# Gate biases written into PSUM by ScalarE, dense products moved ahead of x's products, states written straight into the histories

### What does this kernel compute?

```python
# layer 0: an LSTM (H = D = 512), h0 = cond
a = x_t @ Wx + b + prev_h @ Wh
i, f, o = sigmoid(a[:, :H]), sigmoid(a[:, H:2*H]), sigmoid(a[:, 2*H:3*H])
g = tanh(a[:, 3*H:])
next_c = f * prev_c + i * g
next_h = o * tanh(next_c)
# layer 1: 16-tap convolution of cond with x, projections, a linear scan over time, y @ Wo + bo
# layer 2: x @ (base_layer + low-rank part made from cond)
# layer 3: a gated recurrence over z = the sum so far, h0 = cond
gate = sigmoid(h @ Wh.T + z_t @ Wz.T + b)
h_new = tanh(h * (1 - alpha) + gate * z_t)
```

### What does the change do?

The bias is laid out in `small` as the banks hold it, and ScalarE copies it into each gate bank (p_fig as soon as that bank is transposed, p_og behind the output gate's sigmoid); all later matmuls add to it. The bias matmuls and their setup go. TensorE's dense products (`side_products`, the code of before in a function) are issued between the state's products and the next step's input products. The tanh of the cell goes to SBUF (`tanhc`), the new states are written straight into the histories `hist0` and `hist3` in `stage`, and the copies of z and of both states go; `og` moves from SBUF to the PSUM bank that held those. Histories are laid out by step, and the output with them. TensorE's loop over chunks is written out in both versions.

```diff
+            def preset(bank, lo, hi, done):
+                at = SMALL["bias"].start
+                nc.scalar.activation(bank[:, lo % NA:lo % NA + hi - lo], sp[:, at + lo:at + hi], ACT.Copy).then_inc(done, 1)
...
                 if l0:
+                    if next_l0:
+                        act.wait_ge(a_turn, n + 1)
+                        preset(p_a, 0, NA, a_bias)
                     act.wait_ge(a_sum, n + 1)
                     nc.scalar.activation(fi[:, :], gsa[:, 0:2 * W1], ACT.Sigmoid).then_inc(fi_sig, 1)
                     nc.scalar.activation(cpg[:, 2 * W1:3 * W1], gsa[:, 2 * W1:3 * W1], ACT.Tanh).then_inc(g_tanh, 1)
...
                     nc.scalar.activation(og_v[:, x], src, ACT.Sigmoid).then_inc(og_sig, 1)
-                if has_l3(*after(c, p, s)[::2]):
-                    cn, pn, sn = after(c, p, s)
-                    if l3:
-                        act.wait_ge(hlgz_done, g3 + 1)
-                    q, t = l3_at(pn, sn)
-                    if t == 0:
-                        act.wait_ge(x3_done, KT * (cn - 2))
-                    zat = (q * S + t) * W1
-                    nc.scalar.activation(hx[:, 3 * W1:4 * W1], z3[:, zat:zat + W1], ACT.Copy).then_inc(z_taken, 1)
-                if l0 or l3:
+                    if next_l0 or next_l3:
+                        preset(p_b, NA, NA + NB, b_bias)
...
                     act.wait_ge(cp_new, n + 1)
...
-                if l0 or l3:
-                    act.wait_ge(h_split, 2 * n + 4)
-                if l0:
-                    nc.scalar.activation(step_cols(hist0, p, s), kb(hx, W1), ACT.Copy).then_inc(h_kept, 1)
...
-                    nc.scalar.activation(step_cols(hist3, q, t), kb(hx, 2 * W1), ACT.Copy).then_inc(h3_kept, 1)
...
                 if l0:
                     if sn == 0:
                         pe.wait_ge(x_split_lo, 2 * (cn + 1))
-                    if not first:
-                        pe.wait_ge(a_turn, n + 1)
-                    for j in range(KT):
-                        mm(rows(p_a, j, 0, NA), sel_s[:, j * J:(j + 1) * J], bias_s[:, 0:NA], start=True, stop=False,
-                           skip_group_check=True)
+                    pe.wait_ge(a_bias, 1 if first else n + 2)
...
                 if l0 or l3:
-                    if not first:
-                        pe.wait_ge(b_turn, n + 1)
-                    for j in range(KT):
-                        mm(rows(p_b, j, 0, NB), sel_s[:, j * J:(j + 1) * J], bias_s[:, NA:NA + NB], start=True,
-                           stop=False, skip_group_check=True)
+                    pe.wait_ge(b_bias, 1 if first else n + 2)
...
                 for s in range(S):
                     state_products(c, s)
+                    side_products(c, s)
                     input_products(c, p, s, False)
...
-                    tt(mm_v[:, 1:4:2], og_v[:, 2:4], hx_v[:, 2:4], ALU.mult).then_inc(hlgz_done, 1)
+                    if t == 0:
+                        dve.wait_ge(x3_done, KT * (c - 2))
+                    tt(mm_v[:, 1:4:2], og_v[:, 2:4], pair(h3_old, z_at), ALU.mult).then_inc(hlgz_done, 1)
...
-                       hx_v[:, x].rearrange("p x (k b) -> p x k b", b=B), ALU.mult).then_inc(h_split, 1)
+                       parts_at(0, h3_at, lo, hi).rearrange("p x (k b) -> p x k b", b=B), ALU.mult).then_inc(h_split, 1)
                     if l0:
-                        tt(hx[:, W1:2 * W1], og[:, 0:W1], hx[:, 0:W1], ALU.mult).then_inc(h_f32, 1)
+                        tt(stage[:, h0_at:h0_at + W1], og[:, 0:W1], tanhc, ALU.mult).then_inc(h_f32, 1)
                         dve.wait_ge(h_f32, n + 1)
                     dve.wait_ge(h_split, 2 * n + 3)
-                    tt(h_v[:, lo * KT:hi * KT, 2, :], kb(hx, (1 + lo) * W1, (hi - lo) * W1), h_v[:, lo * KT:hi * KT, 1, :],
+                    tt(h_v[:, lo * KT:hi * KT, 2, :].rearrange("p (x k) b -> p x k b", k=KT),
+                       parts_at(h0_at, h3_at, lo, hi).rearrange("p x (k b) -> p x k b", b=B),
+                       h_v[:, lo * KT:hi * KT, 1, :].rearrange("p (x k) b -> p x k b", k=KT),
                        ALU.subtract).then_inc(h_split, 1)
```

More of the change, by code:

```diff
@@ L32 @@
                   ("b2", 2 * KT * R), ("alpha", W1), ("bp", 1), ("bs", 1), ("a_dt", 2), ("mask", C), ("ident", P),
-                  ("bias", NA + NB), ("bias_row", 3), ("bias_sel", KT * J)):
+                  ("bias", NA + NB)):
     SMALL[_name] = slice(_at, _at + _n)
@@ L40 @@
 DVE_AE = DVE_NORM + KT
-DVE_LORA = 33
-SETUP_DVE = DVE_LORA + 4 * KT + 2 * KT + 3
+DVE_LORA = 24
+SETUP_DVE = DVE_LORA + 4 * KT + 2 * KT + 4
 PE_HIDDEN = 2
@@ L132, in cond_resid_kernel @@
         decay_t = sb("decay_tile", C, parts=N)
[L133 to L138, removed]
+        RINGC = 2 * S * W1
+        HIST0, HIST3, Z3, WIN0 = W1, W1 + RINGC, W1 + 2 * RINGC, W1 + 3 * RINGC
+        WIN = KT * (HALO + C)
+        stage = sb("stage", WIN0 + 2 * WIN)
+        tanhc = stage[:, 0:W1]
+        hist0, hist3, z3 = (stage[:, a:a + RINGC] for a in (HIST0, HIST3, Z3))
+        win = stage[:, WIN0:WIN0 + 2 * WIN]
         z3_s = sb("z3_split", 4 * S * W1, bf16)
@@ L142, in cond_resid_kernel @@
         x_res = sb("x_res", KT * C)
-        hist0 = sb("h_history", 2 * KT * C)
-        WIN = KT * (HALO + C)
-        win = stage[:, 4 * S * W1:4 * S * W1 + 2 * WIN]
         conv = sb("conv", KT * C)
@@ L157, in cond_resid_kernel @@
         fi = sb("sig_f_i", 2 * W1)
-        og = sb("o_one_leak_gate", 4 * W1)
         mm_ = sb("fc_hl_ig_gz", 4 * W1)
@@ L177, in cond_resid_kernel @@
         hid = x2
-        r1, r2 = x_res, hist0
         w2_s = [conv_s, x2_s]
         hid_s = v_s[0][:, 0:2 * W1]
-        lrt = hist0
+        lrt = stage[:, 2 * PIECE:2 * PIECE + KT * P]
         def pb(name):
@@ L187, in cond_resid_kernel @@
         p_m = [p_m0, p_m1]
-        p_hx, p_cpg = pb("p_tanhc_h_h3_z"), pb("p_c_pre_g")
-        hx, cpg = p_hx[:, 0:4 * W1], p_cpg[:, 0:3 * W1]
+        p_ol, p_cpg = pb("p_o_one_leak_gate"), pb("p_c_pre_g")
+        og, cpg = p_ol[:, 0:4 * W1], p_cpg[:, 0:3 * W1]
         small_in, piece_in = sem("small_in"), [sem("piece_in_even"), sem("piece_in_odd")]
@@ L197, in cond_resid_kernel @@
         a_mm, b_mm = sem("fig_mm"), sem("og_mm")
+        a_bias, b_bias, banks_open = sem("fig_bias_set"), sem("og_bias_set"), sem("banks_open")
         a_turn, a_sum, b_turn, b_sum = sem("fig_turned"), sem("fig_summed"), sem("og_turned"), sem("og_summed")
@@ L200, in cond_resid_kernel @@
         fcig_done, hlgz_done, cp_new = sem("fcig_done"), sem("hlgz_done"), sem("cp_new")
-        h_split, h_f32, h_kept, h3_kept, z_taken = (sem(n) for n in ("h_split", "h_f32", "h_kept", "h3_kept", "z_taken"))
+        h_split, h_f32 = sem("h_split"), sem("h_f32")
         halo_moved, win_done, win_hi, win_lo, u_mm = (sem(n) for n in ("halo_moved", "win_done", "win_hi", "win_lo", "u_mm"))
@@ L217, in parts_of, with slot_at, pair, parts_at @@
             return t[:, :].rearrange("p (x w) -> p x w", x=n)
-        def step_cols(t, q, s):
-            return t[:, q * KT * C:(q + 1) * KT * C].rearrange("p (k c) -> p k c", k=KT)[:, :, s * B:(s + 1) * B]
+        def slot_at(first, q, t):
+            return first + (q * S + t) * W1
+        def pair(a, b):
+            return stage[:, a:2 * b - a].rearrange("p (x w) -> p x w", x=2)[:, :, 0:W1]
+        def parts_at(a, b, lo, hi):
+            if hi - lo == 2:
+                return pair(a, b)
+            at = b if lo else a
+            return stage[:, at:at + W1].rearrange("p (x w) -> p x w", x=1)
         def tile(t, k):
@@ L362, in window @@
                 if k == 0:
-                    pool.wait_ge(h_kept, S * c)
+                    pool.wait_ge(h_f32, S * c)
                     pool.wait_ge(res_loaded, 16 * c)
@@ L366, in window @@
                         pool.wait_ge(halo_moved, c)
-                hist = hist0[:, (1 - p) * KT * C + k * C:(1 - p) * KT * C + (k + 1) * C]
-                nc.gpsimd.tensor_tensor(win_of(1 - p)[:, k, HALO:HALO + C], tile(x_res, k), hist,
-                                        ALU.add).then_inc(win_done, 1)
+                by_time = lambda t: t.rearrange("p (t b) -> p t b", b=B)
+                nc.gpsimd.tensor_tensor(by_time(win_of(1 - p)[:, k, HALO:HALO + C]), by_time(tile(x_res, k)),
+                                        by_step(hist0, 1 - p)[:, k], ALU.add).then_inc(win_done, 1)
             def conv_low(c, half):
@@ L383, in output @@
                 if half == 0:
[L384 to L387, removed]
+                    last = S * c + LAG - (0 if has_l3(c, LAG) else 1)
+                    pool.wait_ge(h_split, 2 * last + 4)
+                cols = slice(p * S * W1 + half * HALF, p * S * W1 + (half + 1) * HALF)
+                nc.gpsimd.tensor_tensor(hist3[:, cols], z3[:, cols], hist3[:, cols], ALU.add).then_inc(out_done, 1)
             def body(c, p):
@@ L479, in _ @@
             act.wait_ge(setup_dve, SETUP_DVE)
+            def preset(bank, lo, hi, done):
```

(88 more changed lines are left out.)

1 line of the change is left out of this document (removed).

### What did one profiled run look like?

One profiled execution on the slowest core, in us unless ns is written; L12 is line 12 of the kernel. 1 busy time (PEld: TensorE's weight loads), 2 busy tenths in 40 slices (PEclk: granted clock), 3 DMA queues, 4 the chain that ended last, 5 costly groups with the idle time before them and its releaser, 6 DMA issues.

```text
span 3338.5 us, 236836 instructions
## 1 busy us (share of the span) xinstructions
PE 3008.4 (90%) x106624; PEld 2290.3 (69%) x106624; DVE 2425.9 (73%) x7154; ACT 1621.6 (49%) x5248; POOL 1253.1 (38%) x1542
## 2 busy tenths in 40 slices
PE   1598999999999999999999999999999999999875
PEld 1466677777777777777777777777777777777654
DVE  5668777777777777777777777777777777777764
ACT  4434455455554544554455445555454555445542
POOL 0024434444343334434333444344344434433430
PEclk9999999999999999999999999999999999999875
DMA  7300000000000000000000000000000000000000
GB/s 266 141 17 17 17 17 24 24 24 18 24 17 18 24 24 24 18 24 17 24 18 24 24 24 18 23 18 17 25 24 24 24 18 24 17 18 24 16 16 15
DMA packets 17540, 99.35 MB, mean 30 GB/s; under 512 B 1840, under 2 KB 1840, under 8 KB 14528
## 3 DMA queue, kind: packets, MB, share of 16 engines
q1 hardware_dynamic: 16448, 83.58, 6.6%
HBM read 66.80 MB, written 16.78 MB: 25 GB/s over the span
## 4 chain that ended last, share of the span: by engine, by line
PE 62%; DVE 22%; issue 7%; ACT 6%; DMA 2%; DVEq 1%; POOL 0%; POOLq 0%; SPq 0%; ACTq 0%
PE p_fig L655 13%; PE p_fig L690 9%; PE p_fig L695 8%; PE p_m L724 6%; PE p_og L710 5%; PE p_og L667 5%; PE p_og L676 5%; PE p_proj L599 4%; PE p_og L701 4%; DVE gates_turned L1007 4%; PE p_fig L650 2%; DVE o_gate_turned L1013 2%; DVE p_c_pre_g L1029 2%; DVE states_split L1036 2%; DVE fc_hl_ig_gz L1024 2%
## 5 line engine op out<-in xcount | busy, mean ns | idle before, releaser
L354 POOL TENSOR_TENSOR conv<-conv,conv_products 128x256 f32<-128x256 f32 x960 | 704.0, 747 | 1238.5 <-DVE o_gate_sums L1016 1143.8
L1007 DVE STREAM_TRANSPOSE gates_turned<-p_fig 128x384 f32<-128x384 f32 x512 | 296.7, 580 | 346.1 <-PE p_fig L695 309.8
L690 PE MATMUL p_fig<-wh_lo,states_split 128*32 128x384 bf16 x8192 | 429.2, 329 | 70.2 <-DVE states_split L1036 65.4
L503 ACT ACTIVATE sig_f_i<-fig_sums 128x128 f32<-128x128 f32 x512 | 158.5, 310 | 603.3 <-DVE fig_sums L1010 599.6
L655 PE MATMUL p_fig<-wx_lo,x_split 128*32 128x384 bf16 x8192 | 424.6, 326 | 0.4 <-issue 0.3
L655 PE MATMUL p_fig<-wx_hi,x_split 128*32 128x384 bf16 x8192 | 424.8, 326 | 0.0
L695 PE MATMUL p_fig<-wh_hi,states_split 128*32 128x384 bf16 x8192 | 423.7, 327 | 0.0
L493 ACT ACTIVATE conv_products<-stage,small_params 128x256 f32<-128x256 f32 x960 | 422.8, 504 | 0.0
L895 DVE SCALAR_TENSOR_TENSOR p_conv<-stage,small_params,p_conv 128x256 f32<-128x256 f32 x896 | 403.3, 479 | 0.0
L528 ACT ACTIVATE h_history<-p_tanhc_h_h_z 128x64 f32<-128x64 f32 x512 | 114.8, 224 | 493.0 <-DVE states_split L1043 493.0
L690 PEld LDWEIGHTS p_fig<-wh_lo,states_split 128*32 128x32 bf16 x8192 | 172.3, 96 | 227.1 <-DVE states_split L1036 96.6
(11 more groups left out here) (169 smaller groups left out, 6956.1 us busy)
## 6 DMA issues: line engine op xcount, KB each, us to landing
stage<-pieces_dram SPq DMA_DIRECT2D x15, 2048.0 KB, 8.0
x_in<-xT_dram SPq DMA_DIRECT2D x34, 512.0 KB, 3.3
x_res<-xT_dram SPq DMA_DIRECT2D x32, 512.0 KB, 3.2
out_dram<-stage SPq DMA_DIRECT2D x32, 512.0 KB, 2.8
small_params<-small_dram SPq DMA_DIRECT2D x1, 685.5 KB, 3.4
conv_products<-cond_dram SPq DMA_DIRECT2D x1, 32.0 KB, 4.0
```

Source lines behind the costliest of these rows:

```text
L354: nc.gpsimd.tensor_tensor(t, t, prod[:, (n % RING) * C:(n % RING + 1) * C], ALU.add).then_inc(conv_add, 1)
L690: mm(rows(p_a, j, 0, NA), hs[:, k * HS:k * HS + 2 * B], gates(wh, 1, k, j, 0, NA), start=False, stop=False, skip_group_check=True)
L1007: nc.vector.transpose(tza[:, :], p_a[:, 0:NA]).then_inc(a_turn, 1)
```

### What were the times without the change?

| What | Value |
|---|---|
| Median of three runs | 3339.07 us |
| Profiled execution, its own time | 3340.61 us |
| Its span | 3338.5 us |
| PE, PEld busy | 3008.4 us (90%), 2290.3 us (69%) |
| DVE, ACT, POOL busy | 2425.9 us (73%), 1621.6 us (49%), 1253.1 us (38%) |
| Chain that ended last | PE 62%, DVE 22%, issue 7%, ACT 6%, DMA 2% |
| ACT L503, 128 columns, mean | 310 ns |
| ACT L493, 256 columns, mean | 504 ns |
| ACT L528 and L519, 64 columns, mean | 224 and 228 ns |
| POOL L354, 256 columns, mean | 747 ns |
| PE waits for the states (L690 on DVE L1036) | 65.4 us in 138 waits |
| PE waits for the turned bank (L650 on DVE L1007) | 51.7 us in 95 waits |

### What did the forecast say?

TensorE bounds the steps with dense work, the recurrence's chain the others. 3339 - 100 (bias matmuls) + 33 (L1043's waits) = 3272; with some holes filled by dense work 3265 us, 3215 to 3325 us eight times in ten.

### Did it help?

Faster: a run takes 2.6% less time than it did.

The changed kernel took 3252.06 us (median of four runs, 3251.48 to 3252.21) beside 3339.34 us for the kernel before (four runs) on the same chip: ratio 0.9737, 95% interval 0.9720 to 0.9754, 87 us less. Forecast were 3265 us and a range of 3215 to 3325 us.

A forecast was written before the change was run, and what follows sets the result against it.

The forecast's parts named there:

- TensorE sets the eleven of sixteen steps with dense work, 0.28 us each, about 100 us: In dense steps, removing bias matmuls from TensorE should show fully: 3.1 us a chunk, about 100 us over 33 chunks.
- x's products must wait for ScalarE's copy, and dense work fills that hole: After p_fig's turn, x's products wait about 0.6 us; dense work, where there is any, fills the hole.
- the copies into the histories fall away where they cost little: On ScalarE, the copies into the histories, 0.22 us each, fall away behind the states, where they cost little.
- the split's low half waits for GpSimd, and each of the five light steps pays 0.2 us, 33 us in all: L1043 often waits 0.3 to 0.4 us; five light or VectorE-bound steps pay about 0.2 us, some 33 us in all.
- some holes filled: Dense work filling some of TensorE's holes takes the forecast from 3272 to 3265 us.
- The other side that was forecast: L1043's and bias-copy waits lengthen every step's chain by 0.8 us, past 5.97 us: about 3360 us; slower given 0.09.
- the sigmoids of f and i: ScalarE's copy runs beside VectorE's sum, so these start some 0.2 us later; L1020 still ends about with the output gate's sigmoid.

### Why was the prediction right, and where its terms were off?

**The main cause.** The gain is the bias matmuls' time in the steps whose length is TensorE's own work. Such a step took 5.97 us and takes 5.70 us, and the eight small matmuls had held TensorE for 0.28 us. Leaving them out of the kernel before, with nothing in their place and nothing else changed, gave a ratio of 0.9732 (0.9716 to 0.9748), the whole change 0.9737 (0.9720 to 0.9754). What the rest of the change adds and takes comes out near zero: about 25 us gained by the order against about 31 us lost by the states in SBUF, as the balance below shows.

**The step "TensorE sets the eleven of sixteen steps with dense work, 0.28 us each, about 100 us": right, a little too high.** A step is counted from one transposition of p_fig to the next, and its position is its number, 0 to 15, in the chunk; the light ones, without dense work, are 3, 4, 5, 6 and 8. With the bias matmuls alone left out the kernel was 2.7% shorter, 89 us of 3339, nine of the eleven dense steps fell by 0.24 to 0.31 us, and the light ones at 5, 6 and 8 did not fall at all. The forecast counted the full gain in 33 chunks, but the first chunk has no dense work and did not gain, and position 11 gave only 0.05 us and position 15 no clear gain. In the whole change positions 1, 2, 12, 13 and 14 show the term cleanly: each fell by 0.27 us. Position 9 fell by only 0.01 us: the split's low half takes 0.84 us there instead of 0.29, and TensorE waits 0.22 us for it.

**The step "x's products must wait for ScalarE's copy, and dense work fills that hole": right, and its weight was not seen.** ScalarE's copy starts when p_fig is turned and takes 0.49 us, so x's products can start about 0.6 us after the turn's end instead of right behind it. In a dense step the profile after shows dense matmuls running on 0.46 us past the copy's end. With the dense work put back behind x's products, and all else as changed, the kernel took 3431.3 us, 1.0219 (1.0202 to 1.0236) of the kernel before: slower than no change. TensorE then waited for the copy 504 times instead of 184, and the dense step rose to 6.20 us. Moving the dense work without touching the bias gave only 0.9926. So the order is worth 4.8% of the time before to the kernel with the copies and 0.7% to the one with bias matmuls: it earns by hiding a wait that another part of the same change makes.

**The step "the copies into the histories fall away where they cost little": wrong.** They stood behind the new states, off the chain, but at the head of ScalarE's side work, and waited for the split to end, so everything after them in ScalarE's order came late. With order and bias copies as changed but the copies of the states kept, the kernel took 3293.64 us (ratio 0.9812), and the step in which ScalarE changes its tables took 6.97 us instead of 5.64. Leaving out just those copies from it gave 3232.23 us (0.9643) and 5.66 us for that step. They cost 56 us beside the bias copies. Part of that is the clock: TensorE waits up to 2.4 us in that step for the late bias copy, and in twelve chunks its granted clock then fell to 0.5 (1.2 GHz) and the step took about 8.6 us instead of 6.97, about 19 us in all. With the copies left out, and in the change, the clock never fell in a step.

**The step "the split's low half waits for GpSimd, and each of the five light steps pays 0.2 us, 33 us in all": right mechanism and sum, wrong place.** The low half of the state's bf16 split went from 279 to 520 ns in the mean. In the change it started 371 times while a GpSimd operation ran, and then took 650 ns in the mean; the other 195 took 274 ns. Before, with one input in PSUM, the 373 that started beside a running GpSimd operation took 281 ns. It takes 0.84 us at positions 5 and 8, 0.78 at 6, and still 0.29 at 3 and 4. So two of the five light steps pay nothing, and positions 5, 6 and 8 grew by 0.48, 0.74 and 0.57 us, 1.79 us together. Some 0.3 us of this is only moved: position 7 took 5.28 us in the change and 5.55 and 5.61 us in the two kernels whose split reads PSUM, because the transposition that ends position 6 comes late, so that more of TensorE's work falls ahead of it: in one chunk of the change TensorE's last set of state products for p_og had started 0.19 us before that transposition, in the one with the split reading PSUM it started 0.07 us after it. What the states in SBUF cost in the end is seen from the kernel with the same order and bias copies, the split reading PSUM and no copies of the states: 0.9643 beside 0.9737, 31 us. That this meets the forecast's 33 us is luck, since too much in three steps and nothing in two cancelled.

Starting GpSimd's second group after the split brought the instruction back to 279 ns, which shows GpSimd as the cause, but the time rose to a ratio of 0.9850. The wait moved to the sum of f, i and g (599 ns instead of 361), where it delays all that follows in the step, and TensorE waited 28 us, where it had waited 0.9, for results that GpSimd now wrote later. How much of the loss is which was not separated. The Trainium skill, page "SBUF — State Buffer", section "SBUF: two separate sides", says that GpSimd and a VectorE operation with two SBUF inputs contend for one port pair, held for a whole instruction. The traces agree: a sum that started 0.04 us after a GpSimd operation of 1.27 us took 1.45 us, and in the kernels where one input of the low half lay in PSUM it took 278 to 279 ns in the mean, with GpSimd's work placed as in the change.

**The balance.** Taken from ratios, times 3339 us, and as if they added up, single changes give: bias matmuls left out 89 us less (forecast 100), the dense work moved alone 25 us less (forecast 7, as "some holes filled"), states in SBUF 31 us more (forecast 33). Together 83 us less, and the change measured 87; by the intervals of the ratios each term is uncertain by 5 to 10 us. So the forecast missed 3252 us by 13 because the order was worth about 18 us more than it was given, while the bias matmuls were worth about 11 us less. The timelines agree: the steps of a chunk fell by 3.04 us together, and over 32 chunks the distance from the first step to the last fell by 90 us, less than 32 times that, since the early chunks have less dense work and the first, with none, grew by 3.1 us. The other side that was forecast, a chain 0.8 us longer in every step, did not come: the sigmoids of f and i started 0.04 us later after the transposition (1.05 us instead of 1.01; forecast 0.2), and the output gate's sigmoid still came after them, at 1.70 us as before. ScalarE's relief at position 4, which fell by 0.89 us, was not foreseen; by the runs above it comes from the missing copies of the states.

**What stays open.** The kernel without the state copies and with the split reading PSUM is 31 us shorter than the change, but it keeps no states and still copies z, so 31 us is the price of the direct histories only as far as nothing else in it counts, and no kernel that keeps the states without these waits was tried. Positions 7 and 10 gained more than TensorE's 0.27 us, 0.87 and 0.62. At 7 the moved dense work alone gave 0.32, the missing bias matmuls alone 0.27, order and bias copies together 0.60; the last 0.27 came with the states in SBUF and is part of what position 6 grew by. At 10 the kernel without bias matmuls took 5.57 us, the one with order and bias copies 5.55, the same without state copies 5.27 and the change 5.26, so the rest there is ScalarE's relief; why it shows at this step was not looked into. Why the clock fell in twelve chunks and not in others with the same wait is open too.

### What carries over to other kernels?

Work moved from a full engine to an idle one pays in the steps where the full engine's own work is the step; count those steps, not the average. The move makes a new wait at the hand-over, and it needs independent work of the full engine to stand exactly there: here the same matmuls, placed behind or ahead, made 1.0219 or 0.9737. A copy that is off the chain still heads its engine's queue, and a wait in it delays all behind it; the wait that this makes on TensorE can cost its clock as well. An operand moved from PSUM to SBUF can tie VectorE to GpSimd. Steps counted from one instruction to the next trade time with their neighbours: sum them before a step's gain is explained.

### What did the runs show of the hardware that was not expected?

VectorE's wait for GpSimd can take in the next operation too. The low half of the split that started at 1516.33, when a GpSimd add had just ended and the next had started at 1516.29, lasted until 1517.16, 0.15 us past that second add's end (1517.02). It did not wait for the whole run of GpSimd's operations: the third had begun at 1516.97 and ran on to 1518.31. In the mean the low half was 0.84 us long at positions 5, 8, 9, 11, 14 and 15.

Shifting such a wait is not neutral. With GpSimd's work later, the split's low half lost 241 ns (520 to 279) and the gates' sum gained 238 ns (361 to 599), the two nearly the same, and the kernel was 1.1% longer.

ScalarE's lateness reached TensorE's clock. After a wait of 1.7 to 2.4 us for the bias copy the granted clock fell from 1.0 to 0.5 (2.4 to 1.2 GHz) in twelve steps of the kernel that copies both the biases and the states, and such a step took about 8.6 us instead of 6.97.
